# Reordering a fused AdaLN block: sums, gate, projections and a three-stage FFN

## The diff under test

The ca column is taken after the sa sums on VectorE. All eight ga pieces are loaded before slot 0; the gate moves from slot 16 to 18, the wpost pieces come one to a slot (19 to 22, 24 to 27), the first projections at 28, 29, 32, 35, and VectorE adds a projection one slot later. Four of the first K evictions go to ScalarE, and one part of tile 6 is evicted later. In the FFN h2 has two buffers (hb[2] and the memory of wpost), h2 is made two blocks ahead, the first x2 reload comes at slot 116, and TensorE does R(0) before the last two projections.

```diff
-POST_AT = {22: 0, 24: 1, 28: 2, 33: 3, 45: 4, 51: 5, ...
+POST_AT = {28: 0, 29: 1, 32: 2, 35: 3, 45: 4, 51: 5, ...
-STG_AT.update({18 + i: [("wpost", 2 * i), ("wpost", 2 * i + 1)] for i in range(4)})
-STG_AT.update({24 + 3 * i + j: [(("wr", "cb")[j], i)] for i in range(8) for j in range(2)})
+STG_AT.update({19 + i + i // 4: [("wpost", i)] for i in range(8)})
+STG_AT.update({28 + 5 * i // 2 + j: [(("wr", "cb")[j], i)] for i in range(8) for j in range(2)})
...
+    def h2_of(f):
+        return wt[3] if f % 2 else hb[2]
...
-            if ct in (1, 3, 5):
-                transposes(4 + ct // 2)
+            if ct in (3, 5, 7):
+                transposes(3 + ct // 2)
...
-            if g == 16:
+            if g == 18:
                 gate(0, "ga")
...
-        post(15)
-        post(16)
...
         for kind, f, i in f_units():
             if f == 0 and kind == "k2":
                 continue
+            if (kind, f, i) == ("v2", 0, 0):
+                post(15, next_bank)
+                post(16, next_bank)
...
+        def normed(f):
+            new = [NTILE + tl for tl in FB[f]]
+            for j, n in enumerate(new):
+                stats(n)
+                if j:
+                    norm(new[j - 1])
+            norm(new[-1])
...
-        column(0, "ca")
         for ct in range(8):
             mod("sa", ct)
+        column(0, "ca")
         column(1, "sa")
...
+        for i in (0, 1, 2, 7):
+            k_evict(0, i)
         evict(6)
-        for i in range(8):
-            k_evict(0, i)
...
-            if g in POST_AT:
-                post(POST_AT[g], 0)
-                post(POST_AT[g], 1)
-            if g == 16:
+            if g - 1 in POST_AT:
+                post(POST_AT[g - 1], 0)
+                post(POST_AT[g - 1], 1)
+            if g == 18:
                 gate(0, 1.0)
...
+        normed(1)
         for tl in (15, 16):
             post(tl, 0)
             post(tl, 1)
         for f in range(6):
-            new = [n for n in range(NTILE + 3 * f + 3, NTILE + 3 * f + 6) if n < 2 * NTILE]
             if f:
                 mix_r(f)
-            for j, n in enumerate(new):
-                stats(n)
-                if j:
-                    norm(new[j - 1])
-            if new:
-                norm(new[-1])
+            if f < 5:
                 first_column(f + 1)
-                last_column(f + 1)
                 mix_diff(f + 1)
                 mix_k(f + 1)
+            if 0 < f < 4:
+                normed(f + 2)
             for i in range(2 * len(FB[f])):
                 rv(f, i)
+            if f == 0:
+                normed(2)
...
             if kind == "k2" and f:
                 relu2(f, i)
+                if f == 1 and i == 7:
+                    h2_evict(2)
             elif kind == "r":
                 r_evict(f, i)
-                if f < 5 and i == 3:
-                    h2_evict(f + 1)
+                if f < 4 and i == 5:
+                    h2_evict(f + 2 if f else 1)
...
-        for n in range(48, 52):
+        for n in range(48, 56):
             stage(n)
...
+            if g == 116:
+                for tl in FB[1]:
+                    load_x(NTILE + tl)
```

More of the change, by code:

```diff
@@ L55 @@
 LN_AT = {3: 7, 9: 8, 15: 9, 27: 10, 33: 11, 39: 12, 51: 13, 56: 14, 61: 15, 66: 16, 75: 17, 81: 18, 87: 19}
-POST_AT = {22: 0, 24: 1, 28: 2, 33: 3, 45: 4, 51: 5, 57: 6, 63: 7, 75: 8, 81: 9, 87: 10, 93: 11, 105: 12, 111: 13, 117: 14}
+POST_AT = {28: 0, 29: 1, 32: 2, 35: 3, 45: 4, 51: 5, 57: 6, 63: 7, 75: 8, 81: 9, 87: 10, 93: 11, 105: 12, 111: 13, 117: 14}
 STG_AT = {8 + i: [("ga", i)] for i in range(8)}
-STG_AT.update({18 + i: [("wpost", 2 * i), ("wpost", 2 * i + 1)] for i in range(4)})
-STG_AT.update({24 + 3 * i + j: [(("wr", "cb")[j], i)] for i in range(8) for j in range(2)})
+STG_AT.update({19 + i + i // 4: [("wpost", i)] for i in range(8)})
+STG_AT.update({28 + 5 * i // 2 + j: [(("wr", "cb")[j], i)] for i in range(8) for j in range(2)})
 STG_AT.update({48 + i: [("sb", i)] for i in range(8)})
@@ L170, in build_program @@
     a_re, a_ka, a_th = sem("act_relu"), sem("act_ka"), sem("act_tanh_r")
+    a_k0 = sem("act_k0")
     d_h0, a_h0, d_q0, d_hx = sem("dv_h0"), sem("act_h0"), sem("dv_q0"), sem("dv_hevict_next")
@@ L202, in xbuf @@
             return xt[t % 3], s_xt[t % 3], (6, 5, 5)[t % 3] + t // 9
-        if t // 3 % 3 == 1:
+        if t // 3 % 3 == 2:
             return (gt, acc, xc[1])[t % 3], s_xf[t % 3], t // 9
@@ L224, in pt_of, with dve_k @@
         return PT[:]
+    def dve_k(b, ot):
+        return 8 * b + ot - 3 if b else (ot + 1 if ot < 3 else 4)
     def act_q(b, ot):
@@ L270, in transposes @@
                 t.wait_ge(*((d_he, n - 4) if n > 4 else (a_q, 3)))
-            if n in (10, 13):
-                t.wait_ge(d_hx, (n - 7) // 3)
+            if n in (7, 10, 13):
+                t.wait_ge(d_hx, (n - 4) // 3)
             if n == 0:
@@ L305, in qk_unit @@
             else:
-                ps, w, lo, n, done = pd(("k", b, ot), d_k, 8 * b + ot + 1), wt[1], 0, bn + 12, p_k
+                ps, w, lo, n, done = pd(("k", b, ot), d_k, dve_k(b, ot)), wt[1], 0, bn + 12, p_k
             for ct in range(8):
@@ L349, in scores @@
             sc, q, k, x = PA[3 * gn % 2], qb[b % 2], kb[b % 2], shc[gn % 2]
-            t.wait_ge(d_k, 8 * b + 8)
+            t.wait_ge(d_k, dve_k(b, 7))
+            if gn == 0:
+                t.wait_ge(a_k0, 4)
             t.wait_ge(d_sk, gn + 1)
@@ L379, in attend, with post @@
             m.then_inc(p_av, 1)
-        def post(tl):
+        def post(tl, bank=pd):
             r = ROWS[tl]
@@ L385, in post @@
             for hf in range(2):
-                ps = pd(("po", tl, hf), d_po, 2 * tl + hf + 1)
+                ps = bank(("po", tl, hf), d_po, 2 * tl + hf + 1)
                 for h in range(H):
@@ L494, in tensor, with next_bank @@
         m_no = 0
+        def next_bank(key, done, value):
+            nonlocal m_no
+            bk = m_no % 8
+            m_no += 1
+            t.wait_ge(*banks[bk])
+            banks[bk] = (done, value)
+            BANK[key] = FBANK[bk]
+            return FBANK[bk]
         for kind, f, i in f_units():
@@ L502, in tensor @@
                 t.wait_ge(d_wg, 16)
-            bk = m_no % 8
-            t.wait_ge(*banks[bk])
-            ps = BANK[(kind, f, i)] = FBANK[bk]
             if kind == "k2":
-                banks[bk] = (a_ka, 8 * f + i + 1)
-                k2_unit(ps, f, i)
+                k2_unit(next_bank((kind, f, i), a_ka, 8 * f + i + 1), f, i)
             else:
+                ps = next_bank((kind, f, i), a_th if kind == "r" else d_rv, 6 * f + i + 1)
                 tl, hf = FB[f][i // 2], i % 2
                 src, w = (hb[1], wt[4]) if kind == "r" else (kb[1], wt[1])
-                banks[bk] = (a_th if kind == "r" else d_rv, 6 * f + i + 1)
                 r = ROWS[tl]
@@ L518, in tensor @@
                 m.then_inc(p_r if kind == "r" else p_v2, 1)
-            m_no += 1
     def vector(v):
@@ L573, in evict @@
                 v.wait_ge(p_v, 24)
-            for b, at, lo, m in ln_dests(n)[0:1] if n in (9, 12) else ln_dests(n):
+            for b, at, lo, m in ln_dests(n)[0:1] if n in (6, 9, 12) else ln_dests(n):
                 for ct in range(8):
@@ L590, in evict_next @@
             b, at, lo, m = ln_dests(n)[1]
-            v.wait_ge(p_v, 8 * b - 16)
+            if b >= 3:
+                v.wait_ge(p_v, 8 * b - 16)
             for ct in range(8):
@@ L703, in post @@
                             op=ALU.add).then_inc(d_po, 1)
[L705 to L710, removed]
         def first_column(f):
             if f == 0:
+                v.wait_ge(d_he, NTILE - 1)
                 chain(v.memset(h3(hb[2], 0, 1), 0.0))
             else:
-                after()
-                chain(v.tensor_copy(out=h3(hb[2], 0, 1), in_=pc[(f - 1) % 2][:].rearrange("p (c w) -> p c w", c=8)))
+                v.wait_ge(a_hf, f)
+                chain(v.tensor_copy(out=h2_of(f)[:, 0:8 * CW].rearrange("p (c w) -> p c w", c=8)[:, :, 0:1],
+                                    in_=h2_of(f - 1)[:, 0:8 * CW].rearrange("p (c w) -> p c w", c=8)[:, :, NCOL[f - 1]:NCOL[f - 1] + 1]))
         def mix_diff(f):
             n = NCOL[f]
+            h2 = h2_of(f)[:, 0:8 * CW].rearrange("p (c w) -> p c w", c=8)
             after()
@@ L725, in mix_diff @@
                 v.wait_ge(d_xr, f)
-            v.tensor_tensor(out=h3(hb[0], 0, n), in0=h3(hb[2], 1, n), in1=h3(hb[2], 0, n),
+            v.tensor_tensor(out=h3(hb[0], 0, n), in0=h2[:, :, 1:1 + n], in1=h2[:, :, 0:n],
                             op=ALU.subtract).then_inc(d_d, 1)
@@ L735, in mix_k @@
                 i = v.scalar_tensor_tensor(out=qb[1][:, CW * ct:CW * ct + n], in0=hb[0][:, CW * ct:CW * ct + n],
-                                           scalar=cMK[:, ct:ct + 1], in1=hb[2][:, CW * ct:CW * ct + n],
+                                           scalar=cMK[:, ct:ct + 1], in1=h2_of(f)[:, CW * ct:CW * ct + n],
```

(62 more changed lines are left out.)

## The computation

```python
mod = (_silu(c) @ wmod).reshape(4, 6, 1, -1)
sa, ca, ga, sb, cb, gb = (mod[:, i] for i in range(6))
ga = (2 * (ga >= 0) - 1) * jnp.maximum(jnp.abs(ga), 0.25)     # gb likewise
h = _layernorm(x) * (1 + ca) + sa
q, k, v = h @ Wq.T, h @ Wk.T, h @ Wv.T                        # 8 heads of 128; q and k scaled
logits = q_blocked @ k_ctx + rel_shift(q_blocked @ rel_k)     # 12 queries, 24 keys
attn = softmax(tanh(logits / 50) * 50)
x = x + ga * ((attn @ v_ctx) @ Wpost.T)
h = _layernorm(x) * (1 + cb) + sb
prev = h shifted one row down, zero first
r = sigmoid((mu_r * h + (1 - mu_r) * prev) @ W_r.T)
k = (mu_k * h + (1 - mu_k) * prev) @ W_k.T
x = x + gb * (r * (square(relu(k)) @ W_v.T))
```

## Baseline

| | before |
|---|---|
| median of 3 runs | 636.09 us |
| profiled execution | 635.34 us, span of its slowest core 633.7 us |
| spans of the 8 cores | 625.0 to 633.7 us |
| TensorE matmul busy | 511.7 us (81%) |
| VectorE / ScalarE busy | 410.9 us (65%) / 304.1 us (48%) |
| TensorE busy, granted clock, DMA share, 50 to 80 us | 23.35 of 30 us, 0.94, 0.98 |
| the same, 80 to 110 us | 26.70 of 30 us, 1.00, 1.00 |
| the same, 110 to 150 us | 28.32 of 40 us, 0.86, 0.72 |
| the same, 150 to 180 us | 16.37 of 30 us, 0.74, 0.54 |
| the same, 250 to 480 us | 200.65 of 230 us, 0.93, 0.50 |
| chain that ended last | PE 49%, DVE 22%, issue 10%, DMA 9%, ACT 7% |

### Profiler output for the unedited kernel

How to read it: one execution, slowest core, us unless ns; L and a number is a source line. 1 busy time by engine, 2 the same in 40 slices (tenths; PEclk the granted TensorE clock), 3 DMA queues, 4 the chain that set the end, 5 groups by cost and what they waited for, 6 DMA issues and landing times.

```text
span 633.7 us, 9988 instructions; the slowest of 8 cores (625.0 to 633.7 us)
## 1 busy us (share of the span) xinstructions
PE 511.7 (81%) x3136; PEld 285.0 (45%) x3136; DVE 410.9 (65%) x762; ACT 304.1 (48%) x456; POOL 58.6 (9%) x83
## 2 busy tenths in 40 slices
PE   0228788868199998899969988997939989898997
PEld 0124354535045555465535545553415444444452
DVE  5963761698757776869755658433469494939573
ACT  2007755554146655544626776762145454444521
POOL 3100101111011111102010110000101000010100
PEclk9999899896699999999989997998979999899999
DMA  7999999782748887657811687121905152332121
GB/s 217 304 319 315 315 339 249 246 231 61 236 148 266 268 223 253 193 168 206 250 63 68 195 228 208 67 95 47 250 31 190 29 200 50 138 51 81 38 101 37
DMA packets 44835, 110.48 MB, mean 174 GB/s; under 512 B 18704, under 2 KB 19152, under 8 KB 44784
## 3 DMA queue, kind: packets, MB, share of 16 engines
q1 hardware_dynamic: 42736, 104.64, 53.8%
q0 software_dynamic: 2048, 5.21, 3.5%
HBM read 88.58 MB, written 17.81 MB: 168 GB/s over the span
## 4 chain that ended last, share of the span: by engine, by line
PE 49%; DVE 22%; issue 10%; DMA 9%; ACT 7%; SPq 1%; DVEq 1%; POOL 0%; ACTq 0%; POOLq 0%
PE PD L388 10%; PE PD L308 8%; PE PD L318 7%; PE PD L515 5%; PE PA L515 4%; DVE q L735 3%; DVE acc L617 2%; DVE h L748 2%; ACT h L989 2%; PE PA L399 2%; PE PD L399 2%; DMA st<-wmod 2%; PE PD L287 2%; DMA shx<-mir 2%; PE PT L276 2%
## 5 line engine op out<-in xcount | busy, mean ns | idle before, releaser
L308 PE MATMUL PD<-h,wt 128*128 128x420 bf16 (+2 forms) x520 | 100.9, 342 | 3.6 <-DVE k L657 1.9
L388 PE MATMUL PD<-wt,av 128*128 128x512 bf16 (+1 forms) x272 | 67.6, 406 | 12.2 <-DVE wt L649 9.0
L318 PE MATMUL PD<-wt,h 128*120 128x512 bf16 (+1 forms) x320 | 76.3, 393 | 0.0
L1065 POOL TENSOR_TENSOR mv<-mv,c_nh 128x1 f32<-128x1 f32 (+1 forms) x34 | 33.1, 974 | 431.4 <-DVE mv L543 431.4
L308 PEld LDWEIGHTS PD<-h,wt 128*128 128x128 bf16 x520 | 49.3, 99 | 44.3 <-issue 7.9
L318 PEld LDWEIGHTS PD<-wt,h 128*120 128x120 bf16 (+1 forms) x320 | 42.1, 136 | 26.4 <-issue 4.0
L916 ACT ACTIVATE q<-PD,c_q 128x408 bf16<-128x408 f32 (+1 forms) x34 | 20.2, 604 | 67.7 <-PE PD L308 65.3
L702 DVE TENSOR_TENSOR xc<-PD,xc 128x512 f32<-128x512 f32 (+1 forms) x34 | 23.4, 690 | 45.1 <-PE PD L388 45.1
L906 ACT CAST wt<-st 128x1024 bf16<-128x1024 f32 x32 | 33.5, 1062 | 36.1 <-DMA st<-wq 33.8
L956 ACT ACT_TABLE_LOAD x20 | 25.7, 1283 | 49.4 <-PE PA L370 49.3
L388 PEld LDWEIGHTS PD<-wt,av 128*128 128x128 bf16 (+1 forms) x272 | 27.3, 103 | 47.7 <-issue 22.8
(11 more groups left out here) (151 smaller groups left out, 918.0 us busy)
## 6 DMA issues: line engine op xcount, KB each, us to landing
st<-wmod SPq DMA_DIRECT2D x36, 512.0 KB, 7.5
xc<-x_in SPq DMA_DIRECT2D x17, 512.0 KB, 6.2
x2d<-xc SPq DMA_DIRECT2D x16, 512.0 KB, 4.1
out<-st SPq DMA_DIRECT2D x16, 512.0 KB, 2.7
xt<-x_in SPq DMA_DIRECT2D x15, 512.0 KB, 9.1
wt<-wmod SPq DMA_DIRECT2D x12, 512.0 KB, 8.9
st<-wk SPq DMA_DIRECT2D x12, 512.0 KB, 6.2
st<-wv SPq DMA_DIRECT2D x12, 512.0 KB, 9.1
```

The source lines that it names most:

```text
L308: m = t.matmul(out=ps[:, 0:n], lhsT=w[:, 1024 * ct + 128 * ot:1024 * ct + 128 * ot + 128], rhs=hb[b % 3][:, CW * ct + lo:CW * ct + lo + n] ...
L318: mm = t.matmul(out=ps[0:m, 0:512], lhsT=hb[b % 3][:, CW * ct + g0:CW * ct + g0 + m], rhs=wt[2][:, 1024 * ct + 512 * hf:1024 * ct + 512 * ...
L388: m = t.matmul(out=ps[0:r, 0:512], lhsT=avt[tl % 4][:, 128 * h:128 * h + r], rhs=wt[3][:, 1024 * h + 512 * hf:1024 * h + 512 * hf + 512], ...
L1065: g.tensor_tensor(out=mv[n % 3][0:r, 3:4], in0=mv[n % 3][0:r, 2:3], in1=cNH[0:r, :], op=ALU.pow).then_inc(g_pow, 1)
```

## A guess before measuring

The prediction took three stretches as each bound by something else: full DMA engines at the start, TensorE's wait for wpost, its FFN waits for the mix. 3 + 9 + 10.5 = 22.5 us gave 613.5 us, range 603 to 624.

## Timing with the edit

New time over old: 0.9901, so faster.

The changed kernel takes 630.38 us in the median of 8 runs (six of 627.70 to 632.61 us, two of 663 and 690 us), against 635.91 us for the kernel before beside it: a ratio of 0.9901, 95% interval 0.9873 to 0.9929. It is faster by 1.0%, some 6 us, where 22 us were forecast, and 630 us lies above the forecast range.

The account below looks back on a forecast made before the run.

Parts of the forecast that it names:

- 3 us at the start: Start: sums before the column take about 4.8 us off the chain; with DMA engines 98 to 100% busy, 3 us counted.
- 9 in the middle: Around 155 to 175 us: projections four slots later no longer meet unfinished wpost weights; 9 us counted.
- 10.5 in the FFN: FFN: 3.5 us of the first gap kept, and 7 of the later 10.3 us of waits gone.
- The 9 us wait: TensorE stands 9.0 us at the first projection, waiting for gated wpost weights; forecast to go with later projections.
- nearly full: Around 155 to 175 us: the gate's VectorE work stays and VectorE has little room; 9 us still counted.
- 3.5 were counted: FFN up to R(1): R(1) starts near 480.5 instead of 484, so only 3.5 us of the first gap are kept.
- 7 were: FFN's later waits on the mix: 7 of 10.3 us expected to go, with two blocks of lead hiding the transposes.
- forecast idling of TensorE of some 11 us: FFN, between K(1) and R(1): TensorE idles some 11 us while VectorE does rv(0), normed(2), then mix_r(1).
- about 9 were forecast: FFN: VectorE's normed(2), ahead of mix_r(1), takes about 9 us with the GpSimd step.

## Looking back

### Why the prediction was wrong

The forecast was 613.5 us, faster by 22.5, as a sum of 3 us at the start, 9 in the middle and 10.5 in the FFN. Measured were 630.4 us. The direction was right; the middle was wrong in sign.

**What failed: the adds were left out of the sum.** For the middle (attention, up to its last group of queries) the forecast said that projections four slots later (they moved by two to six) no longer meet unfinished weights, and counted 9 us. It did not price the other half of that edit, VectorE's add of each projection one slot later. That is the main cause of the small gain: with the adds alone put back into the projection's slot the changed kernel took 619.5 us, inside the forecast range, 0.9725 of the kernel before instead of 0.9901, and group 15 of the 20 groups of queries began at 360.0 us instead of 368.5. Projections, Q and K units and the relative term take the same three banks of PSUM in turn, and a late add holds two of them. In one such place VectorE stood idle for 3.77 us before a K eviction while a projection, whose add comes later in its program, was ready; TensorE then waited 2.80 us for the bank. Such waits come to 10.4 us on core 0 of the changed kernel (7.2 of them between 240 and 395 us), and to 2.4 us with the adds put back (none of them there). The Trainium skill, "PSUM — Partial Sum Buffer", section "Engine vs sequencer instructions", says that VectorE's queue is strict FIFO; the 3.77 us idle with work ready behind it agrees.

The late adds do not cost everywhere. Made alone on the kernel before they left its time as it was (1.001, 0.9982 to 1.0037), though groups 0 to 19 took 5.4 us longer: 3.1 us came back before R(0), the first FFN product behind attention. There the late add lets `mix_r(0)` and the last normalisation go first, the last projections wait 2.01 us instead of 3.21, and their matmuls take 7.1 us at a granted clock of 1.00 instead of 10.0 us at 0.70 (core 0). In the changed kernel R(0) already stands ahead of the last projections, group 19 to R(0) takes 15.0 us either way, and the cost stays.

**The 9 us wait went away, and little came of it.** TensorE's wait of 9.0 us for the gated wpost weights is gone, as forecast. The scores of group 4 start at 163.0 us instead of 177.9, partly because one projection that stood ahead of them now comes after. By group 6, when four projections are done in either kernel, 3.0 us of lead are left. With adds and slots both as before the last matmul ends 1.6 us after that of the kernel with only the adds put back, so the new slots are worth 1.6 us at most. VectorE has no room left there: it is busy 19.26 of the 20 us from 150 to 170 in the changed kernel, core 0 (columns: us, busy time of TensorE's matmuls and weight loads, VectorE, ScalarE, GpSimd, granted clock, DMA share, GB/s),

```profile
150.00:170.00 20.00, 13.56 (x78) 7.83 (x76) 19.26 (x32) 9.46 (x12) 2.40 (x3) 0.88 0.48 147
```

and TensorE waits for its normalised tiles instead of for its weights, 8.9 us from 110 to 240 us against 4.7 before. The forecast named VectorE as nearly full and then counted the whole wait; that was the second mis-sized term. In the kernel before VectorE was not that full (16.02 of the same 20 us on core 0); it became so when the work was moved together.

**The start gave 0.5 us, not 3.** The ca column did leave the chain, and the first Q matmuls start 2.3 us earlier (49.2 us instead of 51.5). But group 0 starts only 0.5 us earlier, which is less than three kernels with the old start differ among themselves (110.2 to 111.8 us). With the FFN part as the only edit the last matmul ends at 611.5 us, and with the new start in addition at 611.3. The weights come no sooner: the last piece of wrel is cast at 86.7 us in the changed kernel and at 86.5 in the kernel before (median over the cores). The chain of waits of the changed kernel, 50 to 95 us, slowest core (start us, us, what):

```profile
57.72 12.31 DMA wt<-wk
70.10 1.05 ACT wt L923
71.22 11.61 DMA wt<-wrel
...
88.03 1.86 PE PD L336 x64
```

wk's and wrel's loads follow each other, and 312 GB/s move from 50 to 110 us with the DMA engines 100% busy. The Trainium skill, "DMA: Bandwidth & Descriptors", section "Specifications", gives about 358 GB/s as the limit of one core's share of HBM; the 326 GB/s of 50 to 80 us stay under it, and no run here shows the limit itself. The forecast had read the full DMA engines and still counted 3 us.

**The FFN came near its forecast.** From the scores of group 19 to the last matmul the changed kernel is 12.5 us shorter (200.7 us instead of 213.2), where 10.5 were counted, and the FFN part alone on the kernel before measured 0.9788 (0.970 to 0.9875). The sum is partly luck: up to R(1), the second product of block 1, 2.3 us were gained where 3.5 were counted, and behind it 10.2 where 7 were. Which of the FFN's edits gave how much the runs do not part. The forecast idling of TensorE of some 11 us between K(1) and R(1) is there: R(1) starts at 489.92 us on the slowest core after a wait of 9.73 us for mix_r(1), VectorE's mix for that product. Ahead of it VectorE does normed(2), the normalisation of block 2; its timeline on that core:

```profile
476.87 0.69 DVE L552 BATCH_NORM_STATS2 bst<-gate 128x6 f32<-128x512 f32 x1
...
485.35 4.32 DVE L759 SCALAR_TENSOR_TENSOR h<-h,c_mur,wt 128x384 bf16<-128x384 bf16 x8
```

normed(2) runs from 476.87 to 485.3, 8.5 us where about 9 were forecast, and then mix_r(1). Only 0.68 us of later waits on the mix are left, instead of the 10.3 us of waits that the kernel before had there. The other order was tried on the kernel with the adds put back: with normed(2) behind mix_r(1) the wait ahead of R(1) fell to 1.46 us, 3.10, 5.66 and 1.67 us came behind it, and K(1) to the last matmul took 157.6 us instead of 155.4. VectorE then stood idle for 8.32 us instead of 4.02 until ScalarE had evicted block 2, which needs the transposes of what normed(2) makes. So the 9.7 us are not to be had by this order; what would shorten the stage was not tested.

By the stages of the two traces: 0.5 us gained at the start, 5.9 lost from group 0 to 19, 12.5 gained in the FFN; 7.1 us of 625, beside a measured gain of 1.0%. With the adds put back, groups 0 to 19 take 298.2 us instead of 306.0, so the late adds cost 7.8. The 1.9 us by which that is shorter than the 300.1 of the kernel before are not the slots' gain, since with the old slots as well it is 298.4 us; the runs do not tell them from the scatter of the start.

### What to carry to other kernels

When a producer and its consumer are moved apart by a slot, ask what they hold in between: a PSUM bank of a small shared ring is part of the price, and what stands ahead of the consumer in its engine's program adds to it. A wait that is taken away is worth only what the next engine leaves; where that engine is busy 19 of 20 us, count the difference and not the wait. A cost that measures as nothing on one kernel can be hidden in a gap that another edit will close, so test an edit both alone and as the one thing taken out of the whole.

### What the runs showed that was not expected

Late adds that left the kernel before at 1.001 made the changed kernel some 8 us slower by its stages. In attention they cost 5.4 us there and 7.8 here; the rest is mostly that their gain of 3.1 us before R(0) and R(0)'s new place fill the same gap, and that group 0 of the one execution began 1.6 us earlier.

After the 9.73 us in which TensorE waited ahead of R(1), its first 24 matmuls took 7.01 us, where the same 24 of R(3) took 5.34 us. The granted clock of the changed kernel, same core, in the first 3 us of them is 0.50, the half level (1.2 GHz), and from 497 us on 1.00, the full one (2.4 GHz). The kernel before shows the same at its own long wait, ahead of K(1): after 9.77 us the first 24 matmuls took 6.74 us, with a granted clock of 0.50 from 470.9 to 474 us, and the first 24 of K(4) took 4.06. In these two kernels the slow start moved with the wait.
